# A state-space mixer between two channel-mixing layers: chunks of 512 tokens in place of 256, weights loaded in slices

## The chip, the cores and the metric

The kernel runs on one core of a Trainium2 chip. The metric is the device time of one execution in microseconds; the value before is the median of three runs. The engines are PE (TensorE, matrix products and transposes), DVE (VectorE), ACT (ScalarE), POOL (GpSimd) and SP (the queue that issues DMAs); each runs its own instruction list in order, and they meet only at semaphores.

## The reference, cut to what matters

The input is 4 sequences of 2048 tokens with 512 channels, all in float32. A channel-mixing layer (layer norm, token shift, three 512 by 512 products) comes first and last; between them stands the mixer, with 1024 inner channels and 16 states:

```python
x_in = inp - jnp.mean(inp, axis=-1, keepdims=True)
x, z = jnp.split(x_in @ W_in, 2, axis=-1)
x = conv_general_dilated(x, conv_w, (1,), [(1, 2)], feature_group_count=1024) + conv_b   # 4 taps
x = _silu(x)
Bm, Cm = jnp.split(x @ W_x, 2, axis=-1)                 # 16 and 16
delta = jax.nn.softplus(x @ W_dt + b_dt)
def step(h, t):                                          # over the tokens
    dA = jnp.exp(delta_t[:, :, None] * A[None, :, :])    # A is 1024 x 16
    h = dA * h + delta_t[:, :, None] * B_t[:, None, :] * u_t[:, :, None]
    return h, jnp.einsum('bds,bs->bd', h, C_t)
y = (y + x * D) * _silu(z)
out = y @ W_out + inp
```

## The kernel before, in words

Three phases follow one another: the first layer (`ffn_phase`), the mixer (`mixer_phase`), the last layer (`ffn_phase` again). The change lies in the mixer.

The mixer walks over chunks of `T` = 256 tokens, 8 per sequence, 32 in all. The 1024 inner channels are 8 blocks of 128 (`b`), the 16 states 4 groups of `SG` = 4 (`g`). A *unit* `n` is one block with one group, so a chunk has `NU` = 32 units. Channels lie on the partitions, tokens along the row. In a unit:

- ACT writes exp(delta * A) for the four states into PSUM, two states in each of two banks (`decay`, L1151). Three banks (`ps_da`) rotate; `DA_BANK` says which. Before it overwrites a bank it saves the last state of the scan that was there (`keep_psum`, L1135) or of the scan that went to SBUF (`keep`, L1118) in `hst`, where the next chunk's scan finds its start.
- POOL makes delta*u*B for two units at once (`times_b`, L972), into `dbu`.
- DVE runs four scans h = dA*h + dbu (`scan`, L1285): the first two in place in PSUM, the other two into SBUF (`hp`), except in the units listed in `ALL_IN_PSUM`, where all four stay in PSUM. It multiplies the PSUM states by C (`times_c`, L1297, into `hc`; `times_c_second`, L1308, into `hx`); POOL multiplies those in SBUF (`times_c_sbuf`, L991).
- PE sums the products of all states of a block in one PSUM bank by transposing them onto each other (`turn_onto`), ACT copies the sum out (`copy_y`), PE turns it back and adds D*u by a product with a diagonal matrix (`turn_back`), DVE multiplies by the gate (`gated`).

Around the units runs the work for the next chunks: input products (PE), four convolution taps (`first_tap` on ACT, three of `conv` on DVE), SiLUs, B and C products, gate products, dt products with softplus (`relu`, `exp_neg`, `log` on ACT, `add_log` on POOL), output products, residual and copies out. The input, gate and dt products share two PSUM banks (`ps_m`). Tables of unit numbers written by hand (`IN_AT` to `EVAC_AT`, L785 to L805) say at which unit each engine does which of these; an entry below 0 or above `NU` belongs to a neighbouring chunk. Exponential and logarithm share one function table of ACT and SiLU needs another, so `Z_SILU_AT` gathers SiLUs at two units of a chunk, with a table load before and after; `before_visit` names the unit behind, whose order on ACT and DVE is turned so that its first exponentials come ahead.

All weights are in SBUF. SP issues every DMA: tokens, the spread of B and C over the partitions (`spread`, from DRAM), residuals, results. The first scan needs the whole first chunk's convolution, B, C, gate and dt; the last output products and the residual follow the last scan.

## Time and profile before

| what | us |
|---|---|
| three runs | 5169.59, 5170.78, 5173.7 |
| median | 5170.78 |
| profiled execution, its own time | 5169.16 |
| its span | 5167.3 |
| the mixer's loop, first scan to last scan's end | 714.9 to 4549.9 = 3835 |
| before it: first layer and the first chunk's preparation | 714.9 |
| behind it: last outputs and last layer | 617.4 |
| busy in the whole span: PE, DVE, POOL, ACT | 4735.5, 4597.8, 3877.5, 3637.3 |

Busy time counts an engine's instructions, without semaphores, branches and DMA issues. An instruction's duration overlaps with its neighbours', so costs are better read from one start to the next. A wait is put down to what came last before the instruction could start.

### The profile page before, as it was taken

The page shows a single profiled execution, that of the slowest core. Times are in us where ns is not written, and L with a number is a line of the kernel's source. Part 1 is how long each engine was busy: PE and PEld are TensorE (multiplying, and loading weights), DVE is VectorE, ACT ScalarE, POOL GpSimd, SP SyncE. Part 2 cuts the span into 40 slices and gives each one's busy share as a digit, 9 for nine tenths or more (in the row PEclk, how much of TensorE's full clock was granted, in tenths as well). Part 3 has the DMA queues.
Part 4 walks back from the last instruction along what each step waited for, and adds up shares of the span by engine and source line. Part 5 has one row for each costly group of instructions (what it writes and reads, how often), then busy time and mean ns, then how long its engine had stood idle before and what let it go on. Part 6 is the DMA issues. An engine that isn't in the chain of part 4 may idle for free. (4 is left out here: it accounts for less than half of the span.)

```text
span 5167.3 us, 79996 instructions
## 1 busy us (share of the span) xinstructions
PE 4735.5 (92%) x24448; PEld 3805.0 (74%) x24448; DVE 4597.8 (89%) x7668; ACT 3637.3 (70%) x9344; POOL 3877.5 (75%) x1637
## 2 busy tenths in 40 slices
PE   8999989899998989999999998999999999879999
PEld 6777767777777777777777777777777777668887
DVE  6777669999999999999999999999999999967775
ACT  4656557777777877777778777777877777744443
POOL 1111059999999999999999999999999999931110
PEclk9999999999999999999999999999999999989999
DMA  3222331111111111111111111111111111111111
GB/s 84 87 85 74 110 107 42 54 46 46 54 57 55 50 46 46 46 46 46 48 53 50 46 54 56 56 51 46 46 46 46 46 46 46 66 62 49 66 58 41
DMA packets 137375, 291.91 MB, mean 56 GB/s; under 512 B 23280, under 2 KB 40688, under 8 KB 136944
## 3 DMA queue, kind: packets, MB, share of 16 engines
q1 hardware_dynamic: 136944, 286.75, 16.5%
q8 instruction: 199, 3.26, 0.3%
q14 instruction: 232, 1.90, 0.1%
HBM read 218.53 MB, written 68.18 MB: 55 GB/s over the span
## 5 line engine op out<-in xcount | busy, mean ns | idle before, releaser
L982 POOL TENSOR_TENSOR mx_dbu<-mx_bs,mx_du 128x2048 f32<-128x2048 f32 (+1 forms) x513 | 2325.4, 4533 | 134.6 <-DVE mx_hp L1292 130.5
L1161 ACT ACTIVATE mx_ps_da<-mx_dl,mx_a 128x256 f32<-128x256 f32 x4096 | 1777.7, 465 | 91.5 <-DVE mx_hp L1292 54.4
L1292 DVE TENSOR_TENSOR_SCAN mx_ps_da<-mx_ps_da,mx_hst,mx_dbu 128x256 f32<-128x256 f32 x2016 | 1401.0, 738 | 34.7 <-ACT mx_ps_da L1161 29.5
L1292 DVE TENSOR_TENSOR_SCAN mx_hp<-mx_ps_da,mx_hst,mx_dbu 128x256 f32<-128x256 f32 x1568 | 1146.5, 734 | 82.1 <-ACT mx_ps_da L1161 75.6
L1000 POOL TENSOR_TENSOR mx_hp<-mx_hp,mx_cs 128x1024 f32<-128x1024 f32 (+1 forms) x512 | 1072.8, 2098 | 3.6 <-ACT mx_hst L1124 3.6
L1415 PE MATMUL mx_ps_m<-mx_u,mx_w_dt 128*128 128x256 f32 x4096 | 927.4, 379 | 2.6 <-issue 2.6
L1415 PEld LDWEIGHTS mx_ps_m<-mx_u,mx_w_dt 128*128 128x128 f32 x4096 | 759.0, 190 | 96.3 <-issue 3.6
L1397 PE MATMUL mx_ps_m<-mx_hT,mx_w_in 128*128 128x256 f32 x2048 | 524.0, 400 | 230.5 <-DVE mx_u L1270 229.9
L1305 DVE TENSOR_TENSOR mx_hc<-mx_ps_da,mx_cs 128x512 f32<-128x512 f32 x1024 | 687.9, 672 | 2.8 <-PE mx_ps_y L1445 0.5
L1397 PEld LDWEIGHTS mx_ps_m<-mx_hT,mx_w_in 128*128 128x128 f32 x2048 | 377.8, 194 | 341.8 <-DVE mx_u L1270 295.5
L1445 PE MATMUL mx_ps_y<-mx_ident,mx_hc 128*128 128x128 f32 x4096 | 620.0, 274 | 5.3 <-DVE mx_gy L1278 5.3
L1445 PEld LDWEIGHTS mx_ps_y<-mx_ident,mx_hp 128*128 128x128 f32 x3584 | 448.7, 143 | 223.9 <-issue 80.1
L1445 PE MATMUL mx_ps_y<-mx_ident,mx_hp 128*128 128x128 f32 x3584 | 550.0, 277 | 57.0 <-POOL mx_hp L1000 57.0
L247 POOL TENSOR_TENSOR f_rstd<-f_ve,f_half 128x4 f32<-128x4 f32 x48 | 48.4, 1008 | 682.5 <-DVE f_ve L414 682.5
L1386 PE MATMUL mx_ps_m<-mx_hT,mx_w_in 128*128 128x259 f32 x2048 | 510.8, 393 | 52.8 <-ACT mx_dl L1108 47.6
L1144 ACT ACTIVATE mx_hst<-mx_ps_da 128x2 f32<-128x2 f32 x1022 | 172.7, 169 | 485.7 <-DVE mx_hc L1305 481.9
L1445 PEld LDWEIGHTS mx_ps_y<-mx_ident,mx_hc 128*128 128x128 f32 x4096 | 485.0, 142 | 6.3 <-DVE mx_gy L1278 6.2
L1386 PEld LDWEIGHTS mx_ps_m<-mx_hT,mx_w_in 128*128 128x128 f32 x2048 | 381.7, 195 | 125.9 <-ACT mx_dl L1108 54.9
L1425 PE MATMUL mx_ps_c<-mx_w_out,mx_gy 128*128 128x512 f32 x992 | 466.8, 593 | 0.0
L1270 DVE SCALAR_TENSOR_TENSOR mx_u<-mx_ps_m,mx_cw,mx_u 128x256 f32<-128x256 f32 x768 | 357.1, 465 | 30.1 <-ACT mx_u L1043 29.4
L253 POOL TENSOR_TENSOR mx_w_in<-f_xhT 128x2048 f32<-128x2048 f32 x30 | 110.1, 3670 | 324.3 <-ACT f_xhT L303 324.3
L1425 PEld LDWEIGHTS mx_ps_c<-mx_w_out,mx_gy 128*128 128x128 f32 x992 | 169.1, 190 | 118.5 <-issue 118.5
(128 smaller groups left out, 7531.8 us busy)
## 6 DMA issues: line engine op xcount, KB each, us to landing
mx_bs<-bc_scratch SPq DMA_DIRECT2D x128, 512.0 KB, 4.7
mx_cs<-bc_scratch SPq DMA_DIRECT2D x128, 512.0 KB, 4.2
mx_hT<-hT_scratch SPq DMA_DIRECT2D x32, 518.0 KB, 4.2
hT_scratch<-f_h2T SPq DMA_DIRECT2D x16, 1024.0 KB, 9.0
mx_xo<-xs_scratch SPq DMA_DIRECT2D x32, 512.0 KB, 3.6
x_scratch<-mx_xo SPq DMA_DIRECT2D x32, 512.0 KB, 2.9
f_x<-in_L_attn_inp SPq DMA_DIRECT2D x12, 1024.0 KB, 6.5
xs_scratch<-f_x SPq DMA_DIRECT2D x12, 1024.0 KB, 4.3
```

The source lines that it names most:

```text
L982: G.tensor_tensor(dbu[:, n % NM:n % NM + k].rearrange("p n s t -> p (n s) t"), bs[:, g:g + k].rearrange("p n s t -> p (n s) t"), bcast(du[ ...
L1000: G.tensor_tensor(h, h, cs[:, g:g + k, SD:SG, :], ALU.mult).then_inc(s_pr, k - 1 + step_to(n))
L1144: A.activation(hst[:, b, SG * g:SG * g + SD], ps_da[DA_BANK[p]][:, :, T - 1], ACT.Copy).then_inc(s_kd, 1)
L1161: ins = A.activation(ps_da[DA_BANK[p]][:, k, :], dl[:, b % NL, :], ACT.Exp, scale=a_sb[:, b, s:s + 1])
L1270: V.scalar_tensor_tensor(out=q, in0=in_bank(b)[:, step:step + T], scalar=cw[:, step, b:b + 1], in1=q, op0=ALU.mult, op1=ALU.add).then_inc( ...
L1292: ins = V.tensor_tensor_scan(da if in_psum(p) else hp[:, n % NH, k, :], da, dbu[:, n % NM, s, :], 0.0 if first else hst[:, b, SG * g + s:S ...
L1305: V.tensor_tensor(hc[:, n % NC, :, :], ps_da[DA_BANK[2 * n]][:, :, :], cs[:, g, 0:SD, :], ALU.mult).then_inc(s_m2, 1)
L1386: ins = M.matmul(in_bank(b)[:, 0:TH], w_in_sb[:, f, b * P:(b + 1) * P], hT[cp][:, f, :], start=(f == 0), stop=(f == NB - 1))
L1397: ins = M.matmul(m_bank(b)[:, 0:T], w_in_sb[:, f, DI + b * P:DI + (b + 1) * P], hT[cp][:, f, PAD_L:PAD_L + T], start=(f == 0), stop=(f == ...
L1415: ins = M.matmul(m_bank(b)[:, 0:T], w_dt_sb[:, k, b * P:(b + 1) * P], u[:, cp, k, :], start=(k == 0), stop=(k == ND - 1))
L1425: ins = M.matmul(ps_c[:, :], gy[:, cp, b, j * P:(j + 1) * P], w_out_sb[:, b, :], start=False, stop=(b == ND - 1), skip_group_check=True)
L1445: ins = M.matmul(y_sum(b)[:, j * P:(j + 1) * P], pair[:, k, j * P:(j + 1) * P], ident[:, :], is_transpose=True, start=(first and k == 0 an ...
```

## The change

Chunks of 512 tokens, 4 per sequence, 16 in all. A unit is one block with two states of 512 tokens: 8 groups, 64 units a chunk, and the same number of units (1024) and of scanned elements. `decay` writes one exponential per bank, DVE runs two scans of 512 per unit in place of four of 256; `times_c` stands behind the second scan, in place of between the third and the fourth. `ALL_IN_PSUM` has 14 of 64 units in place of 4 of 32. `DA_BANK` is p modulo 3 without the exception for the last half unit.

A product fills a whole PSUM bank, so gate and dt products keep one bank of `ps_m` and the input products, in halves of 256 tokens, get the other. The dt product is cut in three parts, the B and C product in four, each output product into single matmuls; the tables are written anew. SiLUs are gathered at four units a chunk, still two instructions of 128x1024 and two table loads each.

The doubled tiles take the room of the weights: only slices of them lie in SBUF. The centred input weights are copied to DRAM in the mixer's first lines; `w_u`, `w_z`, `w_d` hold one block's slice, `w_o` four rows of blocks. ACT issues these loads (8 + 8 + 8 + 32 in a chunk of 64 units), in its own list, behind a wait for the product that used the slot before. C lies where the input weights were. D*u is no product with a diagonal any more: `skip` on ACT writes it into the PSUM bank of the sum ahead of `turn_back`. Outputs leave one 128-token tile at a time.

```diff
-T = 256
+T = 512
 TJ = T // P
 TH = T + PAD_L + PAD_R
+TI = T // 2
+TIH = TI + PAD_L + PAD_R
 MC = SEQ // T
...
-SG = 4
-SD = 2
+SG = 2
+SD = 1
...
-        SB = ND // 2
-        U_SILU_AT = [SB * NG * k - NU + 5 for k in range(ND // SB)]
-        Z_SILU_AT = [SB * NG * k + 5 for k in range(ND // SB)]
+        SB = ND // 4
+        U_SILU_AT = [SB * NG * k - NU + 1 for k in range(ND // SB)]
+        Z_SILU_AT = [SB * NG * k + 1 for k in range(ND // SB)]
...
+        WU_AT = [NG * b - 80 for b in range(ND)]
+        WZ_AT = [NG * b - 18 for b in range(ND)]
+        WD_AT = [NG * b - 14 for b in range(ND)]
+        WO_AT = [n - NU + 1 for n in OUT_AT[-NW:]] + [n + 1 for n in OUT_AT[:-NW]]
...
-        DA_BANK = [p % NA for p in range(2 * NU - 1)] + [1]
-        ALL_IN_PSUM = (10, 11, 26, 27)
+        DA_BANK = [p % NA for p in range(2 * NU)]
+        ALL_IN_PSUM = (4, 5, 12, 13, 20, 21, 28, 29, 36, 37, 44, 45, 52, 53)
...
-            return ps_m[b % 2]
-            return ps_m[(b + 1) % 2]
+        def in_bank(c, q):
+            return ps_m[q % 2 if is0(c) else 0]
...
+            def load_w_u(c, b):
+
+                if b == 0 and isinstance(c, int) and c == 1:
+                    act.wait_ge(s_ws, 16 * NB)
+                act.wait_ge(s_pi, NI * c + 2 * b)
+                A.dma_start(w_u[:, :, :], w_in_dram[b]).then_inc(s_wu, 16)
...
+            def load_w_d(c, b):
+
+                if not (is0(c) and b == 0):
+                    act.wait_ge(s_pd, ND * c + b)
+                A.dma_start(w_d[:, :, :], w_dt_v[:, :, b * P:(b + 1) * P]).then_inc(s_wd, 16)
+
+            def load_w_o(c, m):
+
+                if isinstance(c, int) and c == LAST:
+                    return
+                if not (is0(c) and m < NW):
+                    act.wait_ge(s_pq, TJ * ND * c + (m - NW + 1))
+                A.dma_start(w_o[:, m % NW, :], w_out_v[:, m % ND, :]).then_inc(s_wo[m % NW], 16)
...
+            def skip(c, cp, b):
+
+                act.wait_ge(s_u, ND * (c + 1))
+                act.wait_ge(s_yt, ND * c + (b + 1))
+                A.activation(y_sum(b)[:, :], u[:, cp, b, :], ACT.Copy, scale=d_sb[:, b:b + 1]).then_inc(s_yd, 1)
 
...
-                if k == 0:
-                    dve.wait_ge(s_da, 2 * NU * i + (p + 1))
-                s = SD * half + k
-                da = ps_da[DA_BANK[p]][:, k, :]
-                ins = V.tensor_tensor_scan(da if in_psum(p) else hp[:, n % NH, k, :], da, dbu[:, n % NM, s, :],
-                                           0.0 if first else hst[:, b, SG * g + s:SG * g + s + 1], ALU.mult, ALU.add)
-                if k == SD - 1:
-                    ins.then_inc(s_sc, 1)
+                s = half
+                dve.wait_ge(s_da, 2 * NU * i + (p + 1))
+                da = ps_da[DA_BANK[p]][:, 0, :]
+                V.tensor_tensor_scan(da if in_psum(p) else hp[:, n % NH, 0, :], da, dbu[:, n % NM, s, :],
+                                     0.0 if first else hst[:, b, SG * g + s:SG * g + s + 1],
+                                     ALU.mult, ALU.add).then_inc(s_sc, 1)
...
-                    scan(i, n, 0, 0, first)
+                    scan(i, n, 0, first)
                     if n - 1 in ALL_IN_PSUM:
                         times_c_second(i, n - 1)
-                    scan(i, n, 0, 1, first)
+                    taps(i, par, n, 1)
                     if before_visit(n):
                         times_c(i, n)
-                    scan(i, n, 1, 0, first)
-                    taps(i, par, n, 1)
+                    scan(i, n, 1, first)
+                    taps(i, par, n, 2)
                     if not before_visit(n):
                         times_c(i, n)
-                    taps(i, par, n, 2)
-                    scan(i, n, 1, 1, first)
                     finish(i, par, n)
                     taps(i, par, n, 3)
 
@@ -1372,70 +1445,89 @@
         def _(pe):
             M = nc.tensor
 
...
-            def input_product(c, cp, b):
-
+            def input_product(c, cp, q):
+
+                b, h = divmod(q, 2)
                 if is0(c):
-                    if b >= 2:
-                        pe.wait_ge(s_cq, b - 1)
-                elif not (isinstance(c, int) and c == 1 and b == 0):
-                    pe.wait_ge(s_rl, ND * (c - 1) + b)
-                if b == 0:
+                    if q >= 2:
+                        pe.wait_ge(s_cq, q - 1)
+                else:
+                    pe.wait_ge(s_cq, NI * c + q)
+                    if h == 0:
+                        pe.wait_ge(s_wu, 16 * (ND * (c - 1) + b + 1))
+                if q == 0:
 
                     pe.wait_ge(s_ht[cp], 8 * (c - cp) + 16)
                 for f in range(NB):
-                    ins = M.matmul(in_bank(b)[:, 0:TH], w_in_sb[:, f, b * P:(b + 1) * P], hT[cp][:, f, :],
+                    w = w_in_sb[:, f, b * P:(b + 1) * P] if is0(c) else w_u[:, f, :]
+                    ins = M.matmul(in_bank(c, q)[:, 0:TIH], w, hT[cp][:, f, h * TI:h * TI + TIH],
                                    start=(f == 0), stop=(f == NB - 1))
...
```

Three places show how the order moves. The first is ACT just behind the SiLUs, from the second table load on (L1245 before). L1144 is `keep_psum`, L1161 the exponentials, L1107 and L1108 the two copies of a dt product, L1124 `keep`, L1068 the copy of a gate product, L1112 the negative exponential. Before:

```order
L1245 ACT_TABLE_LOAD
L1144 ACTIVATE mx_hst<-mx_ps_da0 128x2
L1161 ACTIVATE mx_ps_da0<-mx_dl,mx_a 128x256 x2
L1107 ACTIVATE mx_en<-mx_ps_m1,mx_bdt 128x256
L1108 ACTIVATE mx_dl<-mx_ps_m1,mx_bdt 128x256
L1124 ACTIVATE mx_hst<-mx_hp 128x2
L1068 ACTIVATE mx_gy<-mx_ps_m0 128x256
L1112 ACTIVATE mx_en<-mx_en 128x256
L1161 ACTIVATE mx_ps_da1<-mx_dl,mx_a 128x256 x2
L1144 ACTIVATE mx_hst<-mx_ps_da2 128x2
L1161 ACTIVATE mx_ps_da2<-mx_dl,mx_a 128x256 x2
L1124 ACTIVATE mx_hst<-mx_hp 128x2
```

After; L1220 is `keep_psum`, L1237 the exponentials, L1183 and L1184 the dt copies, L1200 `keep`, L1188 the negative exponential, L1098 and L1106 the loads of dt and output weights:

```order
L1323 ACT_TABLE_LOAD
L1220 ACTIVATE mx_hst<-mx_ps_da0 128x1
L1237 ACTIVATE mx_ps_da0<-mx_dl,mx_a 128x512
L1183 ACTIVATE mx_en<-mx_ps_m1,mx_bdt 128x512
L1184 ACTIVATE mx_dl<-mx_ps_m1,mx_bdt 128x512
L1200 ACTIVATE mx_hst<-mx_hp 128x1
L1188 ACTIVATE mx_en<-mx_en 128x512
L1098 DMA mx_w_d<-in_L0_attn_W_dt 128x8x128
L1106 DMA mx_w_o<-in_L0_attn_W_out 128x512 x2
L1237 ACTIVATE mx_ps_da1<-mx_dl,mx_a 128x512
L1220 ACTIVATE mx_hst<-mx_ps_da2 128x1
L1237 ACTIVATE mx_ps_da2<-mx_dl,mx_a 128x512
```

Between the negative exponential and the next exponential three DMA issues have come in; the gate copy has gone to another unit.

The second is DVE in two units without taps. L1292 is a scan, L1305 `times_c`. Before:

```order
L1292 SCALAR_TENSOR_TENSOR mx_ps_da2<-mx_ps_da2,mx_hst,mx_dbu 128x256 x2
L1292 SCALAR_TENSOR_TENSOR mx_hp<-mx_ps_da0,mx_hst,mx_dbu 128x256
L1305 TENSOR_TENSOR mx_hc<-mx_ps_da2,mx_cs 128x512
L1292 SCALAR_TENSOR_TENSOR mx_hp<-mx_ps_da0,mx_hst,mx_dbu 128x256
L1292 SCALAR_TENSOR_TENSOR mx_ps_da1<-mx_ps_da1,mx_hst,mx_dbu 128x256 x2
L1292 SCALAR_TENSOR_TENSOR mx_hp<-mx_ps_da2,mx_hst,mx_dbu 128x256
L1305 TENSOR_TENSOR mx_hc<-mx_ps_da1,mx_cs 128x512
L1292 SCALAR_TENSOR_TENSOR mx_hp<-mx_ps_da2,mx_hst,mx_dbu 128x256
```

After (L1368 is a scan, L1380 `times_c`, L1347 not among these rows is a tap), a unit of the common order and then the one behind the SiLUs, whose product stands between its scans, and the next unit's first two rows:

```order
L1368 SCALAR_TENSOR_TENSOR mx_ps_da2<-mx_ps_da2,mx_hst,mx_dbu 128x512
L1368 SCALAR_TENSOR_TENSOR mx_hp<-mx_ps_da0,mx_hst,mx_dbu 128x512
L1380 TENSOR_TENSOR mx_hc<-mx_ps_da2,mx_w_in 128x512
L1368 SCALAR_TENSOR_TENSOR mx_ps_da1<-mx_ps_da1,mx_hst,mx_dbu 128x512
L1380 TENSOR_TENSOR mx_hc<-mx_ps_da1,mx_w_in 128x512
L1368 SCALAR_TENSOR_TENSOR mx_hp<-mx_ps_da2,mx_hst,mx_dbu 128x512
L1368 SCALAR_TENSOR_TENSOR mx_ps_da0<-mx_ps_da0,mx_hst,mx_dbu 128x512
L1368 SCALAR_TENSOR_TENSOR mx_hp<-mx_ps_da1,mx_hst,mx_dbu 128x512
```

Before, a scan of the same unit follows each product; now the next unit's first scan does, and a unit takes three rows.

## Rows read from the trace of the kernel before

**Rows 1.** Busy time by window, the loop: length, PE, PEld, DVE, ACT, POOL, clock.
```profile
714.90:4549.90 3835.00, 3472.03 (x18745) 2794.26 (x18743) 3690.55 (x6240) 2982.02 (x8348) 3697.30 (x1531) 0.99 0.14 48
```

**Rows 2.** DVE's waits in the loop: who waited for whom, us, times, longest.
```profile
DVE mx_hp L1292 <- ACT mx_ps_da L1161: 92.5, 80, 1.8
DVE mx_ps_da L1292 <- ACT mx_ps_da L1161: 44.1, 66, 7.2
...
DVE mx_hc L1305 <- PE mx_ps_y L1445: 0.5, 1, 0.5
```

**Rows 3.** Groups of instructions by shape, POOL: count, busy us, mean ns, idle before.
```profile
L982 POOL TENSOR_TENSOR mx_dbu<-mx_bs,mx_du 128x2048 f32<-128x2048 f32 x511 | 2320.7, 4542 | 134.4 <-DVE mx_hp L1292 130.5 <-issue 2.8
...
L1000 POOL TENSOR_TENSOR mx_hp<-mx_hp,mx_cs 128x1024 f32<-128x1024 f32 x384 | 910.6, 2371 | 0.0
```

**Rows 4.** Timeline at one visit, ACT, then DVE: start, us, idle before, releaser.
```profile
2471.18 0.17 ACT L1144 ACTIVATE mx_hst<-mx_ps_da 128x2 f32<-128x2 f32 x1 [0.80 <-DVE mx_hc L1305]
2471.39 0.87 ACT L1161 ACTIVATE mx_ps_da<-mx_dl,mx_a 128x256 f32<-128x256 f32 x2
...
2473.52 1.28 ACT L1240 ACT_TABLE_LOAD   x1
...
2478.13 0.17 ACT L1144 ACTIVATE mx_hst<-mx_ps_da 128x2 f32<-128x2 f32 x1
...
2479.24 1.39 DVE L1292 TENSOR_TENSOR_SCAN mx_hp<-mx_ps_da,mx_hst,mx_dbu 128x256 f32<-128x256 f32 x2 [1.47 <-ACT mx_ps_da L1161]
...
2481.43 1.40 DVE L1292 TENSOR_TENSOR_SCAN mx_ps_da<-mx_ps_da,mx_hst,mx_dbu 128x256 f32<-128x256 f32 x2 [0.48 <-ACT mx_ps_da L1161]
```

**Rows 5.** Timeline of DVE in units without taps.
```profile
2403.09 0.67 DVE L1305 TENSOR_TENSOR mx_hc<-mx_ps_da,mx_cs 128x512 f32<-128x512 f32 x1
2403.67 0.74 DVE L1292 TENSOR_TENSOR_SCAN mx_hp<-mx_ps_da,mx_hst,mx_dbu 128x256 f32<-128x256 f32 x1
...
2404.64 1.39 DVE L1292 TENSOR_TENSOR_SCAN mx_ps_da<-mx_ps_da,mx_hst,mx_dbu 128x256 f32<-128x256 f32 x2
...
2407.83 1.37 DVE L1292 TENSOR_TENSOR_SCAN mx_ps_da<-mx_ps_da,mx_hst,mx_dbu 128x256 f32<-128x256 f32 x2
```

**Rows 6.** Groups of instructions by shape, DVE, whole span.
```profile
L1305 DVE TENSOR_TENSOR mx_hc<-mx_ps_da,mx_cs 128x512 f32<-128x512 f32 x1024 | 687.9, 672 | 2.8 <-PE mx_ps_y L1445 0.5
...
L1292 DVE TENSOR_TENSOR_SCAN mx_ps_da<-mx_ps_da,mx_dbu 128x256 f32<-128x256 f32 x288 | 182.9, 678 | 15.2 <-ACT mx_ps_da L1161 14.6 <-POOL mx_dbu L982 0.6
...
L1278 DVE TENSOR_TENSOR mx_gy<-mx_ps_y,mx_gy 128x256 f32<-128x256 f32 x256 | 102.6, 401 | 8.3 <-PE mx_ps_y L1474 8.3
```

**Rows 7.** The same view, PE's gate products.
```profile
L1397 PE MATMUL mx_ps_m<-mx_hT,mx_w_in 128*128 128x256 f32 x2048 | 524.0, 400 | 230.5 <-DVE mx_u L1270 229.9
```

**Rows 8.** The same view, ACT: exponentials, copies of 256 and of 512 out of PSUM.
```profile
L1161 ACT ACTIVATE mx_ps_da<-mx_dl,mx_a 128x256 f32<-128x256 f32 x4096 | 1777.7, 465 | 91.5 <-DVE mx_hp L1292 54.4
...
L1068 ACT ACTIVATE mx_gy<-mx_ps_m 128x256 f32<-128x256 f32 x256 | 93.4, 365 | 6.7 <-PE mx_ps_m L1397 6.7
...
L1087 ACT ACTIVATE mx_xo<-mx_ps_c 128x512 f32<-128x512 f32 x62 | 35.6, 574 | 0.0
```

**Rows 9.** Timeline of SP's DMA issues; from the page: issues, KB, us to landing.
```profile
665.79 1.37 SPq L916 DMA_DIRECT2D mx_w_dt<-in_L_attn_W_dt  x1
...
2339.63 0.57 SPq L877 DMA_DIRECT2D mx_hT<-hT_scratch  x1
...
2351.40 0.39 SPq L903 DMA_DIRECT2D mx_xo<-xs_scratch  x1
...
mx_bs<-bc_scratch SPq DMA_DIRECT2D x128, 512.0 KB, 4.7
```

**Rows 10.** Timeline of DVE: the first chunk's first and last taps ahead of the loop.
```profile
669.27 1.53 DVE L1270 SCALAR_TENSOR_TENSOR mx_u<-mx_ps_m,mx_cw,mx_u 128x256 f32<-128x256 f32 x3 [6.20 <-ACT mx_u L1043]
...
685.31 1.52 DVE L1270 SCALAR_TENSOR_TENSOR mx_u<-mx_ps_m,mx_cw,mx_u 128x256 f32<-128x256 f32 x3 [0.23 <-ACT mx_u L1043]
```

**Rows 11.** Timeline of DVE: its first instruction of the last layer.
```profile
4562.63 2.47 DVE L404 BATCH_NORM_STATS2 f_stats<-mx_w_in 128x6 f32<-128x512 f32 x4 [0.87 <-PEq L698]
```

516 lines of the change are left out of this document (283 added, 233 removed), and 3 rows, old and new, of the table OUT_AT.

## The prediction

> **What bounds the kernel now.** The page's busy shares come first, then its 40 slices: between the two FFN phases lies one long even stretch, the mixer's loop of 32 chunks, from the first scan at 714.9 us to the end of the last at 4549.9. The view of busy time by window gives that stretch as one row [rows 1]: of 3835 us DVE (VectorE) is busy 3690.6, POOL 3697.3, PE 3472.0, ACT 2982.0. Which of the two full engines sets the pace is told by the waits: DVE waits 136.6 us, all for the exponentials that ACT writes into PSUM (7.2 of it before the first scan) [rows 2], and 3690.6 busy plus about 144 idle is the whole 3835. POOL's own idle time there is spent waiting for DVE's scans [rows 3]. So the loop's length is DVE's work plus what ACT makes it wait, and both are priced below.
>
> Where ACT makes DVE wait is in the timeline [rows 4]. Twice per chunk ACT changes its table, runs two SiLUs and changes back (a "visit": first load at 2473.52, next exponential's state copy at 2478.13, 4.61 us). DVE has then used up the three PSUM banks of exponentials and waits 1.47, and again 0.48 behind the work that piled up: 1.95 us. 64 visits at 1.95 are 125 of the 129 us. Outside visits ACT is ahead.
>
> **DVE's work after the change.** A unit is now two scans of 512 in place of four of 256; the number of units (1024) stays. From one start to the next a unit without extras takes 3.19 us (2404.64 to 2407.83), its product with C 0.58 (2403.09 to 2403.67) [rows 5], so a scan of 256 costs (3.19 - 0.58) / 4 = 0.65. No row has a scan of 512. From above it costs twice that, 1.30; from below, if an element cost what it costs in the products (672 ns at 512, 401 at 256: 1.06 ns an element, 0.13 us fixed), 0.92. But a scan without a state operand lasts 678 ns at 256 [rows 6]; taking off the same 0.13 leaves 2.14 ns an element, twice a product's. I take 0.65 + 0.54 = 1.19, because the fixed part of two instructions of one engine should be alike. Scans: 4096 x 0.65 - 2048 x 1.19 = 225 us saved. The second products in PSUM (14 of 64 units for 4 of 32) are 224 for 128: 96 x 0.58 = +56. Gating products: 256 x 0.31 (0.40 long, and each instruction starts some 0.09 before the one ahead of it ends) become 128 x 0.58, -4. Taps keep their size; 27 more of them come before the first scan, three in at most 1.53 us [rows 10], at 0.38 in the loop's overlap -10. DVE: -183, to 3508 us.
>
> **The others' work.** POOL's costs are 0.2 us fixed and 2.12 ns an element (its rows at 1024 and 2048 [rows 3]). It keeps its 512 big products with B. Of its products with C 50 of 64 units remain where 56 of 64 were, all in pairs: 400 x 2.37 for 384 x 2.37 + 128 x 1.28, -125. Its two small ones become 256 of 1.28 for 512 of 0.74, -50. Together 3697 to about 3522: no bound as long as DVE needs more than that. PE keeps its columns and its 128-column transposes, and loses 512 diagonal products. Its wait of 230 us for the taps before gate products [rows 7], which the bank of its own for the input products removes, is worth nothing in itself: DVE waits for PE once, 0.5 us [rows 2].
>
> **What ACT makes DVE wait after the change.** An exponential of 512 lasts 465 + 213 to 227 ns (copies out of PSUM: 365 at 256, 574 at 512, so about 0.22 more) [rows 8]: 0.69. Two things shrink ACT's lead. The product with C now stands behind both scans of its unit, where before a scan of the same unit followed it; and each bank holds one state. So, from the state copy at k = 0 (just after that product): exponential at 0.21 (as 2471.18 to 2471.39), done at 0.90, the scan that wants it may start at 0.94; DVE, which is at -0.12 + 1.19 = 1.07, comes later by 0.13. ACT's room for everything else is 2 x 1.19 + 0.58 less two exponentials and copies (1.63) = 1.34 us a unit, plus that 0.13.
>
> At a visit: second exponential at 0.97, visit at 1.68, state copy at 6.29, exponential at 6.49, done 7.18, scan at 7.22. DVE has a tap (0.38), two scans, a product, a scan and a product, the last waiting for the scan just ahead of it: it is ready at 5.17. **Wait 2.05**, for 1.47 now. Then ACT has both dt copies (0.57 each at 512), a state copy and the negative exponential, started at 8.36, before the next scan's exponential. Without anything else that starts at 8.88 and the scan waits 1.20 beyond 8.41, for 0.48 now.
>
> Something else is there: ACT now issues the weight loads, 56 per chunk, and at this very place one slice of the dt weights, and in three of four visits two rows of the output weights. Before, every DMA was issued by SP, whose queue is held 0.39 us by a load of 128x2x512, 0.57 by one of 128x4 pieces, 1.37 by one of 128x8 [rows 9]. The slice has 128x8 pieces of 512 bytes: 0.57 to 1.37, I take 0.9, about the middle; an output row 0.4. An issue runs while the exponential before it does, not while the next could be started: with 0.9 + 0.8 from 8.41 on, the scan starts at 10.84 and has waited 2.43; in the fourth visit 1.63; mean 2.23. Bounds: 1.20 if issues cost nothing; 3.3 if they start only when the exponential is done (9.0) and the slice holds ACT for 1.37. A visit then costs 2.05 + 2.23 = 4.28, 64 of them 274 us (208 to 342).
>
> Outside visits: the same issues in the other 64 units with a dt slice exceed the room of 1.47 in half of them by 0.23, 7 us (0 to 30). Where an output tile is copied out and the next residual in (two units a chunk, with logarithm and tap 2.05 us), 0.5 to 0.6, 18 us a run. At each chunk's end banks no longer alternate: unit 0's first exponential goes into the bank of unit 63's last product, so DVE waits 0.94 + 0.12 = 1.06, 15 times: 16 us. The 9 us of idle that no row explains now stay. Sum 324 (251 to 415).
>
> The loop: 3508 + 324 = 3832, 3 us less than now.
>
> **Before and after the loop.** The first chunk's taps now run over 512 tokens in halves: 16 steps in place of 8. They come every (685.31 - 669.27) / 7 = 2.29 us [rows 10], so 18 us more with nothing of the loop beside them. Behind them dt and gate products of 512 cost twice as much each, but one less of each is due before the first scan. The copy of the input weights to DRAM, 4 MB in pieces of 512 bytes, starts about where the 4 MB of dt weights were loaded; the first slices wait for it, and I count 0 for it, up to 15 if it lasts beyond the taps. At the end 12.7 us lie between the last scan and the first FFN instruction (4562.63) [rows 11]; four output products rather than two, one double copy and a product behind the last scan make it 5 longer. Everything in the two FFN phases is the same.
>
> Sum: -3 + 18 + 5 = +20 on the profiled execution's own 5169.2 (span 5167.3 and 1.9 around it; the median of the runs, 5170.8, is 1.6 above): **5189 us**.
>
> **Rivals.**
> Issues that cost ACT nothing. For it: they need no datapath, and ACT is idle 22% of the loop. Against it: SP's rows show 0.39 to 1.37 each. The scan then waits 1.20 in place of 2.23 in 64 visits, and 7 us elsewhere go: 5189 - 66 - 7 = 5116. The Trainium skill, "DMA: Bandwidth & Descriptors", section "Anatomy of one DMA — SWDGE (gpsimd) path", gives about 50 ns for the sequencer's dispatch and calls descriptor generation small, and its section "Issuing engines are not separate DMA queues" calls the issue time usually small; by that rule this rival would be the forecast. This case's rows on SP stand at several times that, and no run here has yet shown an issue on ACT.
>
> ACT's ring bound, slower. The place is the 0.13 us between exponential and scan. It decides as soon as exponential, state copy and two semaphore steps together exceed 1.07: each 0.1 beyond it is paid in some 640 units without extras, 64 us. With issues that also start late (+68 at visits, +20 elsewhere) the time is 5277; the ring alone 5253. For it: the margin is an eighth of the chain. Against it: each link of the chain is a row at 256 with one slope added.
>
> A scan of 512 that is cheaper than 1.19. At 1.10 DVE saves 184 us more, of which the visits take back 4 x 0.09 x 64 = 23: 5028; below that POOL's 3522 holds. Against it: a fixed part of 0.3 where its neighbours have 0.13 to 0.2.
>
> Slices that land too late, so that the split loads do not do what they are for. PE's 3472 us leave 360 of the loop; 384 slices (input, gate, dt) late by 0.94 us each use that up, and at 1.2 us PE needs 3933 and the time is 5290. For it: one buffer each, so a load can't start before the last product from it is done. Against it: each is issued three units (about 11 us) or more ahead of its product, and loads twice as large land in 4.7 us now [rows 9].
>
> **How the numbers follow.** The forecast's case 0.45, by itself 5155 to 5215 and centred on 5189 (of it 0.05 faster, 0.13 same, 0.27 slower); free issues 0.25 (faster); the ring 0.17 (slower); a cheap scan 0.06 (faster); late slices 0.07 (0.02 same, 0.05 slower). A difference under 0.2%, 10 us, can't be told from none here. Faster 0.36, same 0.15, slower 0.49. The range leaves out the cheap scan, the upper half of the ring's case and some tails: 5100 to 5262.
>
> **What would show it.** In the loop of the changed kernel: scans of 512 near 1.26 to 1.29 us long; DVE busy near 3510; waits of DVE for the exponentials near 310 us, at a visit one of about 2.0 and one of 1.2 (issues free) or 2.4 (as on SP); a wait of about 1 us at each chunk's end; on ACT a gap between the negative exponential and the next exponential where the issues stand. The first scan near 733 us. It is wrong in its main step if waits outside visits carry more than 60 us, if DVE waits for POOL, PE or a load, or if the scan of 512 is far from 1.28.

## The result and the profile after

| | before | after |
|---|---|---|
| median of six runs each, us | 5171.2 | 5148.3 |
| span of the profiled execution | 5167.3 | 5144.9 |
| start of the first scan | 714.9 | 739.2 |
| loop, first scan to the end of the last | 3835.0 | 3782.3 |
| from there to the last layer's first instruction | 12.7 | 17.8 |
| the last layer | 604.7 | 605.6 |

The changed kernel takes 0.9956 of the time before, 95% interval 0.9944 to 0.9968: faster by 0.44%, 23 us. The prediction was 5189 (5100 to 5262): the time lies inside its range, on the other side of 5171.

The loop of the changed kernel by window, in the columns of [rows 1]:

```profile
739.19:4521.53 3782.34, 3386.83 (x14849) 2084.65 (x14848) 3505.28 (x4134) 2624.09 (x5620) 3540.18 (x1164) 0.97 0.36 116
```

DVE is busy 3505.3, 185 less than before; the other 277.1 of the loop it is idle, where 144.5 were. So 185 were gained in work and 133 given back in waits. DVE's waits there (who waited for whom, us, times, longest), answering to [rows 2]:

```profile
DVE mx_ps_da L1368 <- ACT mx_ps_da L1237: 135.3, 109, 4.3
DVE mx_hp L1368 <- ACT mx_ps_da L1237: 124.5, 69, 2.1
DVE mx_u L1347 <- ACT mx_u L1114: 5.3, 2, 5.1
DVE mx_ps_da L1368 <- issue: 4.1, 6, 0.8
DVE mx_ps_da L1368 <- POOL mx_dbu L1024: 3.7, 8, 1.7
DVE mx_ps_da L1368 <- PE mx_ps_y L1537: 1.7, 1, 1.7
```

ACT's exponentials still carry nearly all of it. The groups of DVE and POOL (count, busy, mean ns, idle before), answering to [rows 3, 5, 6]:

```profile
L1368 DVE TENSOR_TENSOR_SCAN mx_ps_da<-mx_ps_da,mx_hst,mx_dbu 128x512 f32<-128x512 f32 x936 | 1198.9, 1282 | 107.5 <-ACT mx_ps_da L1237 98.5
L1041 POOL TENSOR_TENSOR mx_hp<-mx_hp,mx_w_in 128x1024 f32<-128x1024 f32 x400 | 942.7, 2357 | 54.6 <-ACT mx_hst L1200 54.6
L1368 DVE TENSOR_TENSOR_SCAN mx_hp<-mx_ps_da,mx_hst,mx_dbu 128x512 f32<-128x512 f32 x600 | 758.4, 1264 | 90.8 <-ACT mx_ps_da L1237 90.7
L1380 DVE TENSOR_TENSOR mx_hc<-mx_ps_da,mx_w_in 128x512 f32<-128x512 f32 x1024 | 687.4, 671 | 3.6 <-DVE mx_hp L1368 0.7
```

A scan of 512 lasts 1.26 to 1.28, as expected from [rows 5, 6].

One visit of ACT in the middle of the run, first ACT, then DVE (start, us, idle before and releaser), answering to [rows 4]. ACTq is ACT's own list of DMA issues:

```profile
2466.46 1.28 ACT L1318 ACT_TABLE_LOAD   x1
2467.75 1.06 ACT L1147 ACTIVATE mx_gy<-mx_gy 128x1024 f32<-128x1024 f32 x1
...
2471.27 0.69 ACT L1237 ACTIVATE mx_ps_da<-mx_dl,mx_a 128x512 f32<-128x512 f32 x1
2471.90 0.67 ACT L1183 ACTIVATE mx_en<-mx_ps_m,mx_bdt 128x512 f32<-128x512 f32 x1
2472.47 0.68 ACT L1184 ACTIVATE mx_dl<-mx_ps_m,mx_bdt 128x512 f32<-128x512 f32 x1
2472.61 0.39 ACTq L1098 DMA_DIRECT2D mx_w_d<-in_L_attn_W_dt  x1
...
2473.11 0.52 ACTq L1106 DMA_DIRECT2D mx_w_o<-in_L_attn_W_out  x1
2473.13 0.62 ACT L1188 ACTIVATE mx_en<-mx_en 128x512 f32<-128x512 f32 x1
2474.02 0.34 ACTq L1106 DMA_DIRECT2D mx_w_o<-in_L_attn_W_out  x1
2474.48 0.69 ACT L1237 ACTIVATE mx_ps_da<-mx_dl,mx_a 128x512 f32<-128x512 f32 x1 [0.72 <-issue]
...
2472.00 1.28 DVE L1368 TENSOR_TENSOR_SCAN mx_hp<-mx_ps_da,mx_hst,mx_dbu 128x512 f32<-128x512 f32 x1 [1.93 <-ACT mx_ps_da L1237]
2475.20 1.29 DVE L1368 TENSOR_TENSOR_SCAN mx_ps_da<-mx_ps_da,mx_hst,mx_dbu 128x512 f32<-128x512 f32 x1 [1.92 <-ACT mx_ps_da L1237]
```

The fourth visit of a chunk, where only the dt slice is issued:

```profile
2592.01 0.39 ACTq L1098 DMA_DIRECT2D mx_w_d<-in_L_attn_W_dt  x1
2592.44 0.20 ACT L1200 ACTIVATE mx_hst<-mx_hp 128x1 f32<-128x1 f32 x1
2592.53 0.62 ACT L1188 ACTIVATE mx_en<-mx_en 128x512 f32<-128x512 f32 x1
2593.05 0.69 ACT L1237 ACTIVATE mx_ps_da<-mx_dl,mx_a 128x512 f32<-128x512 f32 x1
...
2593.77 1.29 DVE L1368 TENSOR_TENSOR_SCAN mx_ps_da<-mx_ps_da,mx_hst,mx_dbu 128x512 f32<-128x512 f32 x1 [1.09 <-ACT mx_ps_da L1237]
```

There the exponential follows the negative exponential at once and the second wait is 1.09; with two rows behind the slice ACT stands idle 0.72 ("issue": nothing that the profile shows holds it) and the wait is 1.92. This visit is one of the longer ones: with rows the second wait lies between 1.67 and 1.98.

The start, DVE, and one row of PE:

```profile
739.19 1.23 DVE L1368 TENSOR_TENSOR_SCAN mx_ps_da<-mx_ps_da,mx_dbu 128x512 f32<-128x512 f32 x1 [3.71 <-ACT mx_ps_da L1237]
745.50 0.48 DVE L1347 SCALAR_TENSOR_TENSOR mx_u<-mx_ps_m,mx_cw,mx_u 128x256 f32<-128x256 f32 x1 [5.08 <-ACT mx_u L1114]
...
729.53 3.79 PE L1463 MATMUL mx_ps_m<-mx_hT,mx_w_u 128*128 128x259 f32 x8 [3.82 <-DMA mx_w_u<-w_in_scratch]
```

The first scan comes 24 us later than before, and behind it DVE stops another 5.1 us for a tap of the next chunk. On PE an input product had waited 3.8 us for its slice of weights; a gate and a dt product and the one for this tap stood behind it in PE's list.

### The profile page after: what moved, and what is told of

Its sections match the earlier page's. It is cut to its first block and busy times, and to the rows that moved or that the text cites. A ratio compares the mean times of both kernels' runs of the same rounds, so it can differ in the third digit from the quotient of the medians.

```text
span 5144.9 us, 68121 instructions
## 1 busy us (share of the span) xinstructions
PE 4680.2 (91%) x20608; PEld 3107.8 (60%) x20608; DVE 4427.8 (86%) x5590; ACT 3284.4 (64%) x6613; POOL 3723.6 (72%) x1269
## 3 DMA queue, kind: packets, MB, share of 16 engines
q14 instruction: 199, 1.63, 0.1%
## 5 line engine op out<-in xcount | busy, mean ns | idle before, releaser
L1237 ACT ACTIVATE mx_ps_da<-mx_dl,mx_a 128x512 f32<-128x512 f32 x2048 | 1403.4, 685 | 89.4 <-issue 32.5
L1368 DVE TENSOR_TENSOR_SCAN mx_ps_da<-mx_ps_da,mx_hst,mx_dbu 128x512 f32<-128x512 f32 x936 | 1198.9, 1282 | 107.5 <-ACT mx_ps_da L1237 98.5
L1499 PE MATMUL mx_ps_m<-mx_u,mx_w_d 128*128 128x512 f32 x2048 | 1001.5, 624 | 95.9 <-ACT mx_gy L1142 92.7
L1041 POOL TENSOR_TENSOR mx_hp<-mx_hp,mx_w_in 128x1024 f32<-128x1024 f32 x400 | 942.7, 2357 | 54.6 <-ACT mx_hst L1200 54.6
L1368 DVE TENSOR_TENSOR_SCAN mx_hp<-mx_ps_da,mx_hst,mx_dbu 128x512 f32<-128x512 f32 x600 | 758.4, 1264 | 90.8 <-ACT mx_ps_da L1237 90.7
L1380 DVE TENSOR_TENSOR mx_hc<-mx_ps_da,mx_w_in 128x512 f32<-128x512 f32 x1024 | 687.4, 671 | 3.6 <-DVE mx_hp L1368 0.7
L1220 ACT ACTIVATE mx_hst<-mx_ps_da 128x1 f32<-128x1 f32 x1023 | 173.3, 169 | 804.6 <-DVE mx_hc L1380 796.9
L1475 PE MATMUL mx_ps_m<-mx_hT,mx_w_z 128*128 128x512 f32 x1024 | 476.4, 608 | 51.5 <-ACT mx_dl L1184 51.5
L1512 PE MATMUL mx_ps_c<-mx_w_o,mx_gy 128*128 128x512 f32 x960 | 474.4, 604 | 35.5 <-ACT mx_ps_c L1156 35.5
L1463 PE MATMUL mx_ps_m<-mx_hT,mx_w_u 128*128 128x259 f32 x1920 | 465.6, 385 | 6.4 <-DMA mx_w_u<-w_in_scratch 6.4
L1368 DVE TENSOR_TENSOR_SCAN mx_ps_da<-mx_ps_da,mx_dbu 128x512 f32<-128x512 f32 x312 | 381.1, 1222 | 39.5 <-ACT mx_ps_da L1237 36.9
L1347 DVE SCALAR_TENSOR_TENSOR mx_u<-mx_ps_m,mx_cw,mx_u 128x256 f32<-128x256 f32 x768 | 357.4, 466 | 50.2 <-ACT mx_u L1114 48.7
```

Source lines behind the costliest of these rows:

```text
L1041: G.tensor_tensor(h, h, cs[:, g:g + k, SD:SG, :].rearrange("p n s t -> p (n s) t"), ALU.mult).then_inc(s_pr, k - 1 + step_to(n))
L1220: A.activation(hst[:, b, SG * g:SG * g + SD], ps_da[DA_BANK[p]][:, :, T - 1], ACT.Copy).then_inc(s_kd, 1)
L1237: ins = A.activation(ps_da[DA_BANK[p]][:, k, :], dl[:, b % NL, :], ACT.Exp, scale=a_sb[:, b, s:s + 1])
L1347: V.scalar_tensor_tensor(out=x, in0=in_bank(c, q)[:, step:step + TI], scalar=cw[:, step, b:b + 1], in1=x, op0=ALU.mult, op1=ALU.add).then_ ...
L1368: V.tensor_tensor_scan(da if in_psum(p) else hp[:, n % NH, 0, :], da, dbu[:, n % NM, s, :], 0.0 if first else hst[:, b, SG * g + s:SG * g ...
L1380: V.tensor_tensor(hc[:, n % NC, :, :], ps_da[DA_BANK[2 * n]][:, :, :], cs[:, g, 0:SD, :], ALU.mult).then_inc(s_m2, 1)
```

## The experiments

All are variants of the changed kernel (called "after", 5148.3); before ran at 5171 to 5174 beside them, and ratios are to before. The table is worked out from DVE's timeline of each: the mean first wait behind a visit, the mean second one (in the three visits of a chunk at units 1, 17, 33, and in the fourth), and all waits (over 0.15 us) at visits and elsewhere between the first and the last scan.

| kernel | time | first | second, three | second, fourth | visits | elsewhere |
|---|---|---|---|---|---|---|
| after | 5148.3 | 1.92 | 1.72 | 1.16 | 227 | 46 |
| rows one unit later | 5121.1 | 1.91 | 1.16 | 1.16 | 201 | 54 |
| dt slices later too | 5139.0 | 1.92 | 1.16 | 1.16 | 214 | 51 |
| dt slice by two issues | 5191.4 | 1.90 | 2.23 | 1.31 | 254 | 60 |
| no table loads | 4983.3 | 0 | 0.96 | 0.40 | 57 | 63 |
| SiLUs one unit later | 5124.4 | 2.88 | 0.38 | 0 | 203 | 53 |
| and negative exponential early | 5088.6 | 2.54 | 0 | 0 | 163 | 58 |
| and rows away | 5073.5 | 2.31 | 0 | 0 | 148 | 53 |

### What the visits are worth in all

```diff
-                        A.preload_act_table_set("silu_and_others")
...
-                        A.preload_act_table_set("natural_log_exp_and_others")
...
-                A.activation(q, q, ACT.Silu)
+                A.activation(q, q, ACT.Copy)
```

> The changed kernel without the four pairs of table loads per chunk in the loop, and with copies of the same size in place of the SiLUs, so the gate and the SiLU of u are left out of what is computed. Theory A (the visits' waits are the whole of what ACT costs DVE, and each is as long as the visit): two loads are 2 x 1.29 = 2.58 us of the 4.61 from the first load to the next state copy; the first wait (1.92) goes, the second loses 0.66: 64 x 2.58 = -165 us, 4983. Rival B (POOL, busy 3540 of the loop's 3782 us, becomes the bound before that): it needs its 3540 and the gaps in which it waits for the scans, so DVE then shows waits for POOL and the gain stops at 80 to 130 us: 5018 to 5068.

4983.3 (ratio 0.9638, 0.9623 to 0.9652): 165 us less, theory A's number (160 between the two profiled executions, so the agreement is good to some 5 us). The first wait is gone and the second is shorter by 0.76. DVE waits for POOL more than in after (3.7), but POOL doesn't bound yet (DVE's waits in the loop of this kernel):

```profile
DVE mx_ps_da L1366 <- POOL mx_dbu L1024: 12.8, 20, 1.7
```

So the 2.58 us of table loads at each of the 64 visits lie on the path with their full length. The SiLUs' own 2 us of a visit were not taken out.

### What an issue costs ACT

```diff
+        WO_AT = [n + {2: 1, 3: 1, 18: 1, 19: 1, 34: 1}.get(n % NU, 0) for n in WO_AT]
```

> The changed kernel with the five loads of output-weight rows that ACT issues in the units 2, 18, 34 of a chunk (behind the SiLUs) and in 3 and 19 issued one unit later. Theory A (an issue on ACT is on DVE's path only behind a visit): in the changed kernel's trace the second wait behind the SiLUs is 1.1 to 1.2 in every fourth visit, where ACT issues only a slice of the dt weights, and 1.7 to 1.9 in the three others, where two rows follow it. With the rows gone all visits show 1.1 to 1.2, so 48 x 0.55 = 26 us less than the changed kernel's 5148: 5122 (5115 to 5130). Rival B (the issues cost the same one unit later, because ACT is still behind there): the wait only moves, 5148 (5143 to 5152), and units 3 and 19 show a new wait of about 0.5 each.

5121.1 (0.9906, 0.9891 to 0.9921): 27 less, against 26 expected. The visits' waits fall by 26, every second wait is 1.16 on average, and no regular wait appears where the rows went (of the 8 us more elsewhere, 7 are a longer stop at the first tap, behind a first scan that came 7 earlier). The same visit of another chunk, DVE:

```profile
1461.64 1.28 DVE L1369 TENSOR_TENSOR_SCAN mx_hp<-mx_ps_da,mx_hst,mx_dbu 128x512 f32<-128x512 f32 x1 [1.93 <-ACT mx_ps_da L1238]
1464.12 1.29 DVE L1369 TENSOR_TENSOR_SCAN mx_ps_da<-mx_ps_da,mx_hst,mx_dbu 128x512 f32<-128x512 f32 x1 [1.19 <-ACT mx_ps_da L1238]
```

Two rows cost 0.55 us where DVE waits for ACT, and nothing a unit later. Then the dt slice, on top of that edit:

```diff
-        WD_AT = [NG * b - 14 for b in range(ND)]
+        WD_AT = [NG * b - 13 for b in range(ND)]
```

> The changed kernel with the rows of the output weights one unit later, as in the run before that measured 5121, and the slices of the dt weights one unit later as well, so that ACT issues nothing in the units behind the SiLUs. Theory A (one issue of 0.39 us runs beside the copies and the negative exponential and costs nothing there; what the prediction charged for it, 0.9 us, was wrong): no change against 5121 (5116 to 5127), the second wait stays 1.1 to 1.2 in all visits. Rival B (the slice holds ACT for its own 0.39 us there): the second wait falls to 0.8, 64 x 0.39 = 25 us less: 5096.

5139.0 (0.9938, 0.9924 to 0.9951), 18 slower than without it, which neither theory had. The term in dispute came out as theory A said: all second waits stay 1.16, so the slice's single issue had cost nothing there. The 18 are elsewhere. In unit 35 the slice now meets two rows and the copy out of an output tile; ACT and its issues there, then DVE:

```profile
2532.38 0.39 ACTq L1099 DMA_DIRECT2D mx_w_d<-in_L_attn_W_dt  x1
2532.86 0.61 ACT L1193 ACTIVATE mx_en<-mx_en 128x512 f32<-128x512 f32 x1
2532.88 1.14 ACTq L1107 DMA_DIRECT2D mx_w_o<-in_L_attn_W_out  x2
2534.14 0.69 ACT L1238 ACTIVATE mx_ps_da<-mx_dl,mx_a 128x512 f32<-128x512 f32 x1 [0.66 <-issue]
...
2534.86 1.29 DVE L1369 TENSOR_TENSOR_SCAN mx_ps_da<-mx_ps_da,mx_hst,mx_dbu 128x512 f32<-128x512 f32 x1 [0.97 <-ACT mx_ps_da L1238]
```

This wait is 1.0 on average in the 16 third visits of a chunk, where 0.24 stood: 12 of the 18. Another 4 stand at the start: by its 41st scan this execution is 3.7 behind the one before (821.5 and 817.8); whether the edit does that is not shown. An issue was free alone beside a long activation and dear as the third of three. The dose (PE's wait for the slice counts both halves):

```diff
-                A.dma_start(w_d[:, :, :], w_dt_v[:, :, b * P:(b + 1) * P]).then_inc(s_wd, 16)
+                for h in range(2):
+                    A.dma_start(w_d[:, 4 * h:4 * h + 4, :],
+                                w_dt_v[:, 4 * h:4 * h + 4, b * P:(b + 1) * P]).then_inc(s_wd, 16)
```

> The changed kernel with each slice of the dt weights loaded by two issues of half the size in place of one; same bytes, same places. Theory A (issues stand one behind the other in ACT's list, each holding it 0.4 to 0.5 us, and only what reaches beyond the negative exponential that runs at the same time delays the next exponential): in the fourth visit, where nothing else is issued, the second half ends about when the negative exponential does, 0 to 0.1; in the three others the two rows behind it come 0.5 later: 48 x 0.5 = 24 us slower, 5172 (5165 to 5182). Theory B (the rows cost because of their waits for PE's products, not because they are issues): the second half has no wait of its own and costs nothing, 5148 (5144 to 5152).

5191.4 (1.0035, 1.0021 to 1.0049): 43 slower, more than theory A's 24; theory B, that only the waits ahead of the rows cost, is out. The three visits pay 0.51 in the second wait, as theory A had it, and the fourth 0.15, together 27 us. Another 14 us lie outside the visits, which theory A had left out: 10 in short waits for exponentials, where ACT has little room and the second issue shows as well, and 4 in the stop at the first tap. PE's output product ahead of the visit shown above ended at 2469.50, 3.6 us before the first row's issue, so the rows did not wait for PE there either.

### Order on ACT around the visits

```diff
-        U_SILU_AT = [SB * NG * k - NU + 1 for k in range(ND // SB)]
-        Z_SILU_AT = [SB * NG * k + 1 for k in range(ND // SB)]
+        U_SILU_AT = [SB * NG * k - NU + 2 for k in range(ND // SB)]
+        Z_SILU_AT = [SB * NG * k + 2 for k in range(ND // SB)]
```

> The changed kernel with the SiLUs one unit later (behind units 2, 18, 34, 50 in place of 1, 17, 33, 49), all else the same: the two dt copies, the negative exponential and the issues that stood behind the second table load now stand ahead of the first one. Theory A (what makes the second wait is the order on ACT behind the SiLUs): the second wait (1.1 to 1.9, mean 1.55) goes; the first one (1.92) grows by what the unit ahead has to do beyond its room of about 1.5 us: two dt copies 1.14, negative exponential 0.52 and issues 0.4 to 0.9 make 0.5 to 1.0. Net -0.5 to -1.1 at 64 visits, -32 to -70: 5080 to 5116, middle 5098. Rival B (ACT has no room at all ahead of a visit, the ring of exponentials holds it to DVE's pace): the first wait grows by the whole 1.55, 5148 (5140 to 5155).

5124.4 (0.9913, 0.9900 to 0.9927), 24 less; theory A's low end was 32, B had 0. The first wait grew by 0.96, the upper end of what was allowed for, and in the third visit of a chunk a second wait stayed, 1.12 on average and up to 1.30, where the copy out of a tile now follows. Both could be named in its trace, and the next two kernels remove them.

```diff
                                 relu(i + s, bb)
+                                if due(Z_SILU_AT, n, i):
+                                    exp_neg(i + s, bb)
...
-        EVAC_AT = [OUT_AT[ND * (j + 1) - 1] + 2 for j in range(TJ)]
+        EVAC_AT = [OUT_AT[ND * (j + 1) - 1] + 2 + (j == 2) for j in range(TJ)]
+        RES_AT[3] = EVAC_AT[2]
```

(the later `exp_neg` of these units is left out).

> The kernel with the SiLUs one unit later, and two more moves: in the units that end with the SiLUs the negative exponential stands right behind the two dt copies, where ACT was idle 0.56 us waiting for DVE's product, in place of right ahead of the table load; and the third output tile is copied out (and the next residual in) at unit 36 in place of 35, which is the unit behind a visit now. Theory A (a visit costs what ACT does between the last exponential ahead of the SiLUs and the first one wanted behind them, less a fixed lead): the table load comes 0.5 earlier, 64 x 0.5 = 33 us, and the second wait of 1.24 that stands only in the third visit of a chunk goes, 16 x 1.24 = 20 us: 5124 - 53 = 5071 (5062 to 5085). Rival B (with less wait for ACT, POOL, whose 3540 us of work are 240 below the loop, makes DVE wait at the chunks' starts): half of it stays, 5097 (5085 to 5110), and DVE shows waits for POOL of over 20 us.

5088.6 (0.9835, 0.9822 to 0.9849): 36 less, of 53 expected. The second wait in the third visit is gone; the first fell to 2.31 only in the fourth visit and stayed 2.59 to 2.67 on average in the others, whose two rows now stood ahead of the table load. DVE waits for POOL 5.4 us, so rival B isn't the reason.

```diff
+        WO_AT = [n + {2: 2, 3: 1, 18: 2, 19: 1, 34: 2}.get(n % NU, 0) for n in WO_AT]
```

> The kernel with SiLUs one unit later, the negative exponential early and the third copy out at unit 36 (5089), and also the rows of the output weights out of the units that end with the SiLUs and of those behind. Its trace without that shows a first wait of 2.61 to 2.67 in the three visits of a chunk that have two rows ahead of the table load, and 2.31 in the fourth. Theory A (issues delay the table load by 0.3): 48 x 0.32 = 15 us less, 5073 (5068 to 5080), all first waits 2.3. Rival B (the delay is PE's or DVE's there): 5089 (5085 to 5092).

5073.5 (0.9810, 0.9797 to 0.9823): 15 less, as theory A had it, and all first waits 2.31:

```profile
2319.32 1.28 DVE L1373 TENSOR_TENSOR_SCAN mx_hp<-mx_ps_da,mx_hst,mx_dbu 128x512 f32<-128x512 f32 x1 [2.31 <-ACT mx_ps_da L1239]
```

This is the fastest version found that computes everything: 1.9% below before, 1.5% below after, by the order of work on ACT, with DVE's order behind the SiLUs moved along. Its loop by window shows DVE's and POOL's work unchanged:

```profile
732.64:4443.70 3711.06, 3374.06 (x14851) 2096.08 (x14850) 3505.15 (x4134) 2618.59 (x5620) 3540.42 (x1164) 0.97 0.37 119
```

### The wait at the chunks' starts

```diff
-        DA_BANK = [p % NA for p in range(2 * NU)]
+        DA_BANK = 2 * ([p % NA for p in range(NU - 1)] + [1])
```

> The changed kernel with another list of banks: the last half unit of each half chunk takes the bank of the scan two before it (which went to SBUF), so that no exponential is written into the bank whose product with C stands just ahead. Theory A (the wait at the start of a chunk, 0.96 to 1.66 us fifteen times, is the bank that unit 63's product holds): it goes, -15 to -19 us: 5131 (5128 to 5136). Rival B (ACT is late at a chunk's start for other reasons, or the wait comes back at the first visit, four scans later): 5148 (5144 to 5152).

5146.2 (0.9951, 0.9937 to 0.9964): nothing. After shows the wait as predicted, 0.96 to 1.66 at the start of 14 chunks and 4.3 once, 21.6 us; with the banks changed it stays. With them ACT's exponential is done long before, at 1209.04, and what the scan waits for is POOL's product with B, although the profile names nothing. One chunk's start of this kernel, ACT, POOL and DVE:

```profile
1208.35 0.69 ACT L1237 ACTIVATE mx_ps_da<-mx_dl,mx_a 128x512 f32<-128x512 f32 x1
...
1207.66 4.54 POOL L1024 TENSOR_TENSOR mx_dbu<-mx_bs,mx_du 128x2048 f32<-128x2048 f32 x1
...
1212.39 1.29 DVE L1368 TENSOR_TENSOR_SCAN mx_ps_da<-mx_ps_da,mx_hst,mx_dbu 128x512 f32<-128x512 f32 x1 [0.89 <-issue]
```

The product ends at 1212.20 and the scan starts 0.19 later. In after both ends lie close together, at the start of another chunk:

```profile
2400.01 0.69 ACT L1237 ACTIVATE mx_ps_da<-mx_dl,mx_a 128x512 f32<-128x512 f32 x1
...
2395.93 4.54 POOL L1024 TENSOR_TENSOR mx_dbu<-mx_bs,mx_du 128x2048 f32<-128x2048 f32 x1
...
2400.74 1.29 DVE L1368 TENSOR_TENSOR_SCAN mx_ps_da<-mx_ps_da,mx_hst,mx_dbu 128x512 f32<-128x512 f32 x1 [0.96 <-ACT mx_ps_da L1237]
```

POOL's product ends at 2400.47 and the exponential at 2400.70, so with the bank free the scan would gain less than 0.1. Two causes of nearly the same length lay over each other: at nine of the 15 chunk starts the exponential ended last, by 0.2 to 0.3, and at five, with waits of 1.44 to 1.66, it had ended 0.45 us or more before the scan, which started 0.19 to 0.22 behind POOL's product. The 4.3 is neither, and its cause is open. Rival B had the time right, but with a late ACT for its reason, which this is not.

### How near the ring is

```diff
+                    A.activation(hst[...], ps_da[DA_BANK[p]][:, :, T - 1], ACT.Copy).then_inc(s_k1, 1)
+                    act.wait_ge(s_k1, NU * i + (n + 1))
                     A.activation(hst[...], ps_da[DA_BANK[p]][:, :, T - 1], ACT.Copy).then_inc(s_kd, 1)
```

> The changed kernel with the state copy out of PSUM ahead of an exponential done twice (0.17 long, 0.21 from start to start), in 1024 places. Theory A (the ring of three banks has 0.13 us left in a unit without extras, as the prediction worked out): 0.21 - 0.13 = 0.08 in some 640 units, 51 us, and twice 0.21 behind each of 64 visits, 27 us: 78 us slower, 5226 (5205 to 5245), with waits of about 0.1 for exponentials all over the loop. Rival B (the ring has more room than that): only the visits pay, 5162 to 5175.

5200.0 (1.0053, 1.0038 to 1.0068): 52 slower, between the two. Visits pay 31 (27 expected). Of the 474 units in the trace that have two scans and one product in the common order and nothing else, 93 take 3.0 to 3.1 us, where 8 did without the edit and 2.95 is the common length in both: the 0.08 is there, but in a part of the units only. The ring is near its limit as the prediction said, not at it.

### More work for DVE during a visit

The idea: the three taps of a product placed ahead of the scan that waits. First with input products one unit earlier and ACT's first tap in the same unit as its product:

```diff
-        IN_AT = [NG // 2 * q - NU - 13 for q in range(NI)]
+        IN_AT = [NG // 2 * q - NU - 14 for q in range(NI)]
...
-                            for q, s in due(IN_AT, n, i, TAPS):
+                            for q, s in due(IN_AT, n, i):
                                 first_tap(i + s, (par + s) % 2, q)
...
                     if before_visit(n):
                         times_c(i, n)
+                        taps(i, par, n, 2)
+                        taps(i, par, n, 3)
                     scan(i, n, 1, first)
```

> As the run with the rows out of the way, and the input products one unit earlier, so that the three convolution taps of every fourth unit fall into the unit behind the SiLUs, all ahead of the scan that waits; ACT's first tap goes ahead of the table load. Theory A (a visit's wait is ACT's absence less the work that DVE still has at hand): DVE has 3 x 0.38 = 1.15 us more at hand, the table load comes up to 0.45 later: 0.7 to 1.15 less at 64 visits, 45 to 74 us: 5000 to 5030, first waits of 1.2 to 1.6. Rival B (POOL bounds: 3540 us of work in a loop of then some 3655 us): DVE's waits for POOL take it back, 5040 to 5073.

5687.5 (1.1001, 1.0986 to 1.1016). One row of ACT's waits tells why; the tap stands in ACT's list ahead of exponentials:

```profile
ACT mx_u L1116 <- PE mx_ps_m L1471: 746.2, 154, 8.0
```

Then with that mended (the taps' place among the scans as above):

```diff
-        IN_AT = [NG // 2 * q - NU - 13 for q in range(NI)]
+        IN_AT = [NG // 2 * q - NU - 15 for q in range(NI)]
...
-                for q, s in due(IN_AT, n, i, TAPS):
+                for q, s in due(IN_AT, n, i, TAPS + 1):
                     conv(i + s, (par + s) % 2, q, step)
```

> The same aim as the run before (5687) with its fault mended: there ACT's first tap stood in the unit of its own input product and ACT waited 746 us for PE. Here the input products come two units earlier than in the changed kernel, ACT's first tap one unit behind its product as ever, DVE's three taps one unit behind that, in the unit behind the SiLUs in every fourth unit, ahead of the scan that waits. Compared with the kernel of 5073. Theory A (a visit's wait is ACT's absence less the work DVE has at hand): 1.15 us more work at hand, table load up to 0.45 later, 64 x (0.7 to 1.15) = 45 to 74 us less: 5000 to 5030, first waits 1.2 to 1.6. Rival B (an input product needs the taps of the half before it, which now come later against it, so PE falls behind and ACT waits for PE in its list again): 5080 or more, with waits of ACT for PE of over 100 us.

5142.0 (0.9943, 0.9930 to 0.9957), slower than 5073.5. The first wait behind the SiLUs fell to 1.28 in most visits, inside theory A's 1.2 to 1.6, but a new wait of 0.46 stands ahead of the table load, in the unit that ACT's first tap now shares. (The 1.80 to 1.85, and 2.85 in the first visit of a chunk, that the next expectation works with are all of a visit's waits together.) DVE at one visit:

```profile
2465.57 1.28 DVE L1373 TENSOR_TENSOR_SCAN mx_hp<-mx_ps_da,mx_hst,mx_dbu 128x512 f32<-128x512 f32 x1 [0.46 <-ACT mx_ps_da L1239]
...
2471.80 1.28 DVE L1373 TENSOR_TENSOR_SCAN mx_hp<-mx_ps_da,mx_hst,mx_dbu 128x512 f32<-128x512 f32 x1 [1.28 <-ACT mx_ps_da L1239]
```

Outside the visits 109 us are waited in place of 53. PE waits for slices that were not moved along (in after's whole loop a single wait of 2.6 us, at 750), and ACT for PE (after: 55.5 us in the same stretch):

```profile
PE mx_ps_m L1471 <- DMA mx_w_u<-w_in_scratch: 90.1, 51, 3.9
...
ACT mx_u L1116 <- PE mx_ps_m L1471: 120.3, 89, 3.7
```

With the slices moved as well:

```diff
-        WU_AT = [NG * b - 80 for b in range(ND)]
+        WU_AT = [NG * b - 82 for b in range(ND)]
```

> As the run before (5142), and the loads of the input-weight slices two units earlier too, by as much as the input products were moved. In the run before PE waited 90 us for these slices (51 times) and ACT, whose first tap stands in its list ahead of exponentials, 120 us for the input products. Theory A (single-buffered slices have to move with their products; the order of the taps is sound): the waits outside the visits, 108 us there and 52 before, go back to about 52, and visits keep their 1.8 to 1.85 for 2.31 (in the first visit of a chunk too, 2.85 there): 5142 - 56 - 16 - some = 5065 at most, and down to 5073 - 33 = 5040. Rival B (it is the products that wait for the taps of the half before): 5120 to 5142, PE's waits for the slices go over into waits for DVE.

5097.2 (0.9851, 0.9835 to 0.9868): the slices' wait is gone and 45 us come back. Between the theories, and no gain on 5073.5. Against that kernel the visits wait 21 us less (127 for 148), but 25 more are waited elsewhere. The largest new place is unit 22 (25 us in 14 chunks), where ACT's tap waits for a late input product ahead of an exponential; ACT, then DVE:

```profile
2221.36 0.56 ACT L1116 ACTIVATE mx_u<-mx_ps_m,mx_cb,mx_cw 128x256 f32<-128x256 f32 x1 [2.82 <-PE mx_ps_m L1471]
...
2222.75 1.28 DVE L1373 TENSOR_TENSOR_SCAN mx_hp<-mx_ps_da,mx_hst,mx_dbu 128x512 f32<-128x512 f32 x1 [1.81 <-ACT mx_ps_da L1239]
```

ACT's waits for input products as a whole are not longer than in the kernel of 5073.5 (70 and 72 us); this one reaches DVE. And DVE's own work in the loop is 13 us more (3518.2 for 3505.2): 59 times two taps follow each other directly and take 0.51 from start to start, where 0.38 was counted, which is 8 of the 13.

## Why the prediction was wrong

The profiled span went from 5167.3 to 5144.9, -22.4. By the prediction's steps:

| step | predicted | measured |
|---|---|---|
| DVE's work in the loop | -183 | -185.3 |
| its idle time there (144.5 before) | +180, to 324 | +132.6, to 277.1 |
| of this, at visits | 274 | 227 |
| of this, the rest | 50 | 50 |
| first scan later | +18 | +24.3 |
| tail | +5 | +5.1 |
| last layer | 0 | +0.9 |
| sum | +20 | -22.4 |

**The work: right.** DVE's 3505 stand against 3508, and the scan's slope of 2.14 ns an element, taken from a scan without state [rows 6], held at 512. PE's old wait for the taps [rows 7] was worth nothing to DVE, as said: in after DVE waits for PE once, 1.7 us. What the bank of its own does by itself was not tried, since in after the dt product and an input product run interleaved and can't share one.

**The issues on ACT: this step failed.** The prediction put the second wait at 1.20 without issues, 1.63 with the slice, 2.43 with slice and rows; measured are 1.16 for the slice alone and 1.72. The free value was right to 0.04. For the slice it took 0.9 us, "about the middle" of 0.57 to 1.37 from SP's rows [rows 9]; its issue lasts 0.39, less than the lower end, and it starts (2472.61) half a microsecond before the negative exponential (2473.13) that stands ahead of it in ACT's list, where the prediction had it start with that exponential (8.41 and 8.36), so that the wait does not show it. That is 0.43 too much in 64 visits, 28 us. The rows cost 0.55 in place of 0.8 in 48, 12 us. Together 40 us, twice the +20 that the prediction had come to, so this term alone turned the sign; the first wait, 1.92 for 2.05, is another 8, and the start took 6 to 11 the other way. Moving each alone told them apart: rows -27 us, slice nothing at the visits.

The rival in which issues cost nothing (5116) was half right: nothing alone, 0.34 to 0.6 each in a row. A page of the Trainium skill, "DMA: Bandwidth & Descriptors", section "Anatomy of one DMA — SWDGE (gpsimd) path", gives about 50 ns for the sequencer's dispatch, for DMAs of gpsimd; this trace shows 0.33 to 0.39 for an issue that stands alone on ACT, so neither that figure nor SP's row for a piece of 128x8 was the price. What that page of the Trainium skill calls usually small, in its section "Issuing engines are not separate DMA queues", is the issue time relative to the DMA itself; that is so here (0.33 to 0.39 us of 2.6 to 4.2 from issue to landing) and does not make the issue free.

**The visits: right in kind.** Waits of 1.92 and 1.16 to 1.72 stand where 2.05 and 1.63 to 2.43 were worked out, and the table loads' removal gave back 165 us, 64 x 2.58.

**The chunks' starts: right in size, wrong in cause.** 1.06 a chunk was predicted from the bank, which is there; but POOL's product with B, which the prediction left out, holds the same scan nearly as long, and in five of 15 starts longer. That all waits outside visits come to the 50 predicted is luck: the starts and the stop at the first tap take 27 where 16 stood, the unit behind an output tile's copy (unit 12, 15 times) 8 where 18 stood.

**The start: too small.** The first scan came 24 us later and DVE stopped another 5.1 behind it, where 18 were counted. The 16 taps were sized rightly (they end 18.5 later than the 8 did), but the term for the slices was "counted 0": PE's wait of 3.8 for a slice held up the input product behind which ACT's first exponential and the tap stand. The eight PE instructions of that product took 3.79 us, at a granted clock of 0.50 (1.2 GHz). In the run with the rows one unit later PE waited 3.1 for the same slice, and the same eight took 1.99 at 1.00 (2.4 GHz). That product there, and the two windows, after first, with the columns of [rows 1]:

```profile
725.52 1.99 PE L1464 MATMUL mx_ps_m<-mx_hT,mx_w_u 128*128 128x259 f32 x8 [3.08 <-DMA mx_w_u<-w_in_scratch]
...
729.50:733.10 3.60, 3.57 (x8) 2.86 (x9) 0.00 (x0) 0.00 (x0) 3.37 (x3) 0.50 1.05 281
...
725.50:727.30 1.80, 1.78 (x8) 1.59 (x9) 0.00 (x0) 0.00 (x0) 1.72 (x2) 1.00 1.02 340
```

There the first scan came at 732.3, near the 733 predicted. But a dt slice landed 13 us after its issue, PE waited 5.4 until then, and DVE stopped 12.1 us: the tap starts at 745.56 there and at 745.50 in after. So first scan and stop count only together, 29 us in both. In the variants with the same lists ahead of the loop the tap came at 743.3 to 748.0, so one execution tells this term to some 3 us. That late slices are the whole of it is argued from the traces and was not tried.

**The ring, the cheap scan, the late slices: not so in the loop.** The ring has room, if little; scans cost what was taken; inside the loop input, gate and dt slices made PE wait 2.6 us once, until products were moved and slices were not. (In the kernel of 5073.5 PE waits 50 us, in 15 places, for the output rows that were moved later; DVE does not show it.) Ahead of it they were late, as just said: 6.2 and 13 us to land where the medians are 2.7 and 4.2. One sum of the ring's rival is off: a ring that binds and issues that also start late make 5189 + 64 + 88 = 5341, and 5277 is the late issues alone.

## What to carry to other kernels

Price an instruction that moves to another engine from that engine's own list, or keep both ends, and look at what runs beside it: here an issue beside a long activation was free, the second and third behind it were not, and they cost mainly where the engine was already behind. Where one engine leaves another waiting at a known place, what counts is the length of the absence less the work at hand; clear the path just ahead and behind before removing work elsewhere. A wait that has the predicted size may have another cause: remove the cause and see if it goes. A weight slice with one buffer is at risk first where other loads crowd it, at the start.

## What the runs showed of the hardware

- A DMA issue on ACT took 0.33 us for an input or gate slice of 256 KB and 0.39 for a dt slice of 512 KB alone, and 0.39 too for half a dt slice, so its time does not go by bytes alone. Directly behind another it took 0.52 (0.34 when it came later), and two in a row behind a third 1.14. It runs while an activation ahead of it in ACT's list is still busy, and the dt slice's issue started 0.5 us before the activation next ahead of it in the list.
- A table load took 1.28 us and the next activation started 1.29 after it; nothing beyond that showed, since taking out two of them per visit gave 165 / 64 = 2.58 (2.5 by the two profiled executions).
- Directly behind a wait of PE of 3.8 us the granted clock was 0.50 for 3.6 us and eight PE instructions of an input product took 3.79; in the run with the rows one unit later, behind a wait of 3.1, it was 1.00 and the same eight took 1.99.
